# A gated delta rule with unnormalised keys, their norms as token scalars, and the decayed queries on VectorE

## The chip, the cores and the metric

One Trainium2 chip, program on all 8 cores; two cores share each batch row of four. The metric is device microseconds of the slowest core, the median over runs. In the text PE is TensorE, DVE is VectorE, ACT is ScalarE, POOL is GpSimd and SP is the engine that issues the weight loads.

## The reference, cut to what matters

The program is a stack of four layers. The change touches only the second, a gated delta rule (16 value heads, 8 key heads, 128 wide) with a packed four-bit MLP beside it.

```python
fused = silu(conv4(x @ w_qkv.T))                 # q, k: 8 heads; v: 16 heads
q, k = l2_norm(q), l2_norm(k)                    # t / sqrt(sum(t*t) + 1e-6)
beta, alpha = sigmoid(x @ w_beta.T), exp(-exp(log_A) * softplus(x @ w_alpha.T + dt_bias))
def step(Sm, (q_t, k_t, v_t, b_t, a_t)):         # q scaled by 128**-0.5
    Sm = Sm * a_t
    u = (v_t - k_t @ Sm) * b_t
    Sm = Sm + outer(k_t, u)
    return Sm, q_t @ Sm
out = (silu(x @ w_gate.T) * rms_norm(ctx)) @ w_out.T
```

## The kernel before

512 tokens are four chunks (c = 0 to 3) of 128. The 16 value heads are worked in four turns (`gi`) of four heads, which share two key heads (`KG` = 2). A turn has these parts, and each engine has its instructions written out by hand in one order, with semaphores between the engines:

- The head: `squares` sums the squares of the two key and two query tiles (feature by token) with a matmul of ones, ScalarE makes the inverse root with Ln and Exp in PSUM, DVE multiplies it in (`norm`). The gram products K K' and K Q' go to PSUM (`gram`), `build_l` multiplies K K' with the decays and the rate beta into L, `build_a` does the same with K Q' into A. `mlp_down` of the turn before (four of them) lies between.
- The first pair, chunks 0 and 1: (1 + L) is inverted in seven levels (`inverse`, s = 0 to 6). A level on TensorE is transposes of the first half (line 900, into X), a product with columns of L (904), other work in its middle (`middle_first`), the product of W and X (914), and work beside it (`beside_first`). On DVE a level is the masked W (1554 or 1559) and the subtraction into Ya, Yb or, in the last level, Y (1566, 1572); ScalarE copies X (1249) and the kept halves (1242). The other tiles' projections (`project`), convolutions (`conv`, three DVE instructions a tile), the gates (`project_gate`) and the building of L and A for chunks 2 and 3 lie in the middles and beside.
- The second pair, chunks 2 and 3: the same levels. In the middles is the MLP's `mlp_up`, beside them are the value transposes (`v_tok`) and the first two steps of the recurrence over chunks: `key_state`, `query_state`, `solve`, `read_and_grow`.
- The tail: the recurrence of chunks 2 and 3, the output norm and product, and the next turn's first four projections and convolutions.

G is the decay of a chunk's queries from its start; DVE clamps it (line 1545) and GpSimd multiplies the normalised queries in (`decayed_queries`, line 1403, sixteen products a turn in the first pair); `query_state` reads it. GpSimd also masks L and A, copies columns of L (`first_columns`) and, in the second pair and the tail, unpacks the MLP's weights (`finish_unit`, lines 219 to 229), whose codes DVE splits (`take_unit`, lines 198, 199) and ScalarE maps. SP issues the next turn's weights when the gates are projected (lines 807, 808), and the codes and scales (187, 188) behind a wait for the eighth convolution. The first `take_unit` of a turn waits for those.

## Time and profile before

| | us |
|---|---|
| median of 3 runs (lowest, highest) | 908.47 (906.65, 924.42) |
| the profiled execution, its own time | 907.29 |
| its span, slowest core (of 898.1 to 905.6) | 905.6 |
| PE busy | 787.9 (87%) |
| DVE busy | 639.2 (71%) |
| ACT busy | 484.7 (54%) |
| POOL busy | 282.7 (31%) |

The changed layer lies between some 145 and 652 us of the span. Busy time counts an instruction from start to end; rows that stand together are merged, with their number behind an x, and the end of a row overlaps the start of the next by about 0.1 us. A bracket is idle time ahead of the row and who ended it.

### The profile page before, as it was taken

What the parts mean: (1) busy time and instruction counts of PE and PEld (TensorE: products, weight loads), DVE (VectorE), ACT (ScalarE), POOL (GpSimd) and SP (SyncE); (2) the same over time, 40 slices, a digit from 0 to 9 for tenths busy, and PEclk for the clock granted to TensorE, in tenths of its full rate; (3) what the DMA queues carried; (4) which work ended last, traced back from release to release, by engine and by line L of the source; (5) the groups of instructions that cost most, each with busy time, mean ns of one, the idle gap of its engine ahead of it and who ended that gap; (6) DMA issues with size and microseconds to landing.
All of it is one profiled execution on the core that took longest, in us unless ns stands there. A gap on an engine that the chain in (4) does not pass through costs nothing. (4 is left out here: it accounts for less than half of the span.)

```text
span 905.6 us, 12476 instructions; the slowest of 8 cores (898.1 to 905.6 us)
## 1 busy us (share of the span) xinstructions
PE 787.9 (87%) x4083; PEld 589.9 (65%) x4083; DVE 639.2 (71%) x1429; ACT 484.7 (54%) x970; POOL 282.7 (31%) x354
## 2 busy tenths in 40 slices
PE   4589966489999899998899997999688999799998
PEld 2244434267986658966589765798455887667777
DVE  5999985697777786777877669765435666668862
ACT  4656613956567655578555695534333343345552
POOL 1164410449565463561636525500110000000000
PEclk9879996689999999999999999999878999799999
DMA  6000003002100003000030040000098400200000
GB/s 187 33 1 0 1 0 123 1 0 66 54 24 24 1 0 119 24 1 25 0 118 24 1 103 1 1 1 1 5 382 258 151 1 1 105 1 1 0 1 12
DMA packets 17439, 41.99 MB, mean 46 GB/s; under 512 B 7392, under 2 KB 8960, under 8 KB 15328
## 3 DMA queue, kind: packets, MB, share of 16 engines
q1 hardware_dynamic: 15712, 30.86, 11.2%
q0 software_dynamic: 1664, 10.34, 3.2%
q8 instruction: 33, 0.54, 0.2%
q14 instruction: 30, 0.25, 0.1%
HBM read 36.67 MB, written 0.26 MB: 41 GB/s over the span
## 5 line engine op out<-in xcount | busy, mean ns | idle before, releaser
L1511 DVE SCALAR_TENSOR_TENSOR dr_qkv<-bank,dr_cw,dr_qkv 128x511 f32<-128x511 f32 (+2 forms) x96 | 71.2, 747 | 7.3 <-ACT dr_qkv L1187 5.0
L1249 ACT ACTIVATE dr_X<-bank 128x256 f32<-128x256 f32 x96 | 36.1, 382 | 70.9 <-PE bank L900 70.8
L850 PE MATMUL bank<-xn_fm,dr_wq 128*128 128x512 f32 x128 | 63.3, 622 | 5.0 <-DVE dr_A L1542 5.0
L914 PEld LDWEIGHTS bank<-dr_W,dr_X 128*128 128x128 f32 x384 | 48.6, 192 | 22.1 <-DVE dr_W L1559 18.1
L914 PE MATMUL bank<-dr_W,dr_X 128*128 128x128 f32 x384 | 52.1, 279 | 11.6 <-DVE dr_W L1559 11.6
L508 POOL TENSOR_TENSOR ma_dbx<-ma_u,ma_b_row 128x512 f32<-128x512 f32 x32 | 43.1, 1352 | 54.5 <-DVE ma_h L610 35.2
L1417 POOL COPY dr_Lc<-dr_L 128x256 f32<-128x256 f32 x96 | 53.4, 607 | 8.6 <-PE bank L904 8.6
L1859 PE MATMUL bank<-e_part,e_w 128*128 128x512 f32 (+1 forms) x200 | 52.9, 408 | 0.8 <-DVE shared L2052 0.8
L327 PE MATMUL bank<-ma_hc,ident 128*128 128x512 f32 x64 | 37.0, 665 | 11.3 <-DVE ma_hc L575 11.3
L610 DVE TENSOR_TENSOR_SCAN ma_h<-ma_da,ma_dbx 128x512 f32<-128x512 f32 x32 | 45.6, 1424 | 1.5 <-POOL ma_dbx L508 0.4
L1859 PEld LDWEIGHTS bank<-e_part,e_w 128*128 128x128 f32 (+1 forms) x200 | 37.0, 194 | 8.9 <-DVE shared L2052 1.2
L1559 DVE TENSOR_TENSOR dr_W<-bank,dr_same 128x256 f32<-128x256 f32 x96 | 37.8, 417 | 6.2 <-PE bank L904 5.3
L1947 ACT ACTIVATE e_hp<-shared 128x512 fp32r<-128x512 f32 (+1 forms) x25 | 15.8, 632 | 47.6 <-DVE shared L2052 47.6
L850 PEld LDWEIGHTS bank<-xn_fm,dr_wq 128*128 128x128 f32 x128 | 23.8, 201 | 26.3 <-issue 19.9
L1390 POOL TENSOR_SCALAR_AFFINE_SELECT dr_L<-dr_L 128x512 f32<-128x512 f32 x16 | 10.1, 634 | 90.8 <-DVE dr_L L1529 90.8
L1572 DVE TENSOR_TENSOR dr_Yb<-dr_Ya,bank 128x256 f32<-128x256 f32 x48 | 20.2, 422 | 25.8 <-PE bank L914 25.2
L1052 PE MATMUL bank<-dr_wo,dr_o 128*128 128x256 f32 x128 | 31.1, 386 | 7.3 <-DVE s_mix L1664 3.1
L2306 POOL MEMSET mla_wv<- 128x512 f32 x1 | 0.5, 524 | 115.6 <-POOLq L49 115.6
L2049 DVE TENSOR_TENSOR shared<-shared,bank 128x512 f32<-128x512 f32 (+1 forms) x25 | 17.2, 687 | 24.7 <-PE bank L1859 23.5
L1885 PE MATMUL bank<-e_w,e_hp 128*128 128x256 f32 (+1 forms) x200 | 32.2, 306 | 1.0 <-DVE e_hp L2001 1.0
L954 PE MATMUL bank<-xn_fm,nv_wgt 128*128 128x256 f32 x128 | 32.9, 380 | 0.0
L1052 PEld LDWEIGHTS bank<-dr_wo,dr_o 128*128 128x128 f32 x128 | 23.4, 190 | 14.6 <-issue 6.5
(392 smaller groups left out, 2233.3 us busy)
## 6 DMA issues: line engine op xcount, KB each, us to landing
e_w<-in_e_w POOLq DMA_DIRECT2D x4, 1328.0 KB, 18.1
dr_wq<-in_dr_wq SPq DMA_DIRECT2D x4, 1024.0 KB, 6.8
e_w<-in_e_w POOLq DMA_DIRECT2D x1, 2560.0 KB, 27.0
e_w<-in_e_w SPq DMA_DIRECT2D x1, 2048.0 KB, 12.4
dr_wg<-in_dr_wg SPq DMA_DIRECT2D x4, 512.0 KB, 8.0
dr_wo<-in_dr_wo SPq DMA_DIRECT2D x4, 512.0 KB, 4.0
mla_wo<-in_mla_wo SPq DMA_DIRECT2D x1, 2048.0 KB, 11.3
mla_wqn<-in_mla_wqn SPq DMA_DIRECT2D x1, 1536.0 KB, 7.4
```

Of the source, the lines that this page charges most:

```text
L327: pe.matmul(y_ps[k][:], ident[:], hc[:, i % 4, :], start=(n == 0), stop=(n == NS - 1)).then_inc(sig["y_used"], 1)
L508: pool.tensor_tensor(dbx[:, i % 4, :], u[:, k, :], b_row[:, n % 3, :], ALU.mult).then_inc(sig["dbx"], 1)
L610: dve.tensor_tensor_scan(h[:, i % 2, :], da[:, i % DA, :], dbx[:, i % 4, :], 0.0, ALU.mult, ALU.add).then_inc(sig["h"], 1)
L850: last = pe.matmul(ps[TILE[i]][:], wq[:, k, i * P:(i + 1) * P], xn_fm[:, k, :], start=(k == 0), stop=(k == K2 - 1))
L914: last = pe.matmul(ps[WB[j]][:, HW + q * P:HW + (q + 1) * P], X[:, j, q, :], W[:, j, of_pair(q)], start=True, stop=True)
L954: last = pe.matmul(ps[MLP][:, n * HS:(n + 1) * HS], w_[:, gi % 2, k, f * P:(f + 1) * P], xn_fm[:, k, z_ * HS:(z_ + 1) * HS], start=(k == 0 ...
L1052: last = pe.matmul(out_cols, o[:, c % 2, h, :], wo[:, h, :], start=(h == 0), stop=(h == HG - 1))
L1249: act.activation(X[:, j].rearrange("p q n -> p (q n)"), ps[XB[j]][:, 0:HW], ACT.Copy).then_inc(sig["xt"], 1)
L1417: pool.tensor_copy(Lc[:, j, s - 1, :].rearrange("p (h n b) -> p h n b", h=HG, n=1 << s), L[:, c].rearrange("p h (b two n) -> p h two n b", ...
L1511: ins = dve.scalar_tensor_tensor(out=qkv[:, i, n:], in0=ps[TILE[i]][:, 0:S - n], scalar=cw[:, i, 3 - n:4 - n], in1=qkv[:, i, n:], op0=ALU. ...
L1559: dve.tensor_tensor(blocks(W[:, j]), blocks(ps[WB[j]][:, 0:HW]), bc(same[s - 1][:], 2, 1 << s), ALU.mult).then_inc(sig["w"], 1)
L1859: last = pe.matmul(ps[2 * (u % 2) + n][0:rows(u), :], l, r, start=(i == 0), stop=(i == len(terms) - 1))
```

## The change

The keys stay as the silu leaves them. ScalarE squares the turned keys (token by feature, `key_square`), DVE sums them to one number per token and head (`key_sums`), and 1 / (sum + eps) is multiplied into the rates of L and of the start state, and its root (`key_norms`, `value_rates`) into the rate of the values. Only the queries keep the norm of before. Since keys are turned in the head now, `k_tok` moves there from levels 5 and 6. `build_a(0)`, `build_a(1)`, the gram products that they need, and `mlp_down(3)` move behind level 0. Projections and gates move one level later, the fourth gate into the middle of level 6, and `conv(7)` behind level 6. `first_halves`, the kept halves of level 0, is done ahead of each pair. The decayed queries become two DVE instructions a chunk, which clamp and multiply at once, in levels 0, 2 and 5 of the second pair and in the tail. GpSimd's masks and column copies stand in another order.

```diff
+        kss, kr2, kr = (sb(n, [P, CH * KG]) for n in ("kss", "kr2", "kr"))
+        br2 = sb("br2", [P, NC])
...
-        ROW, GRAM = (1, 7, 2, 7), (0, 4, 5, 6)
+        ROW, GRAM, KQ = (1, 7, 7, 7), (0, 4, 5, 6), ((6, 0), (6, KG), (5, KG), (6, KG))
...
-        DOWN = (7, 1)
+        DOWN = lambda turn, t: (7, 1, 2, 7)[t] if turn < NG - 1 else (7, 1, 7, 1)[t]
...
         def middle_first(s):
 
             if s == 1:
+                pe.wait_ge(nv["acc"], at("acc", 0))
+                decay_rows(gi, 2)
+                project(4)
+            elif s == 2:
+                pe.wait_ge(sig["a0"], at("a0", 2))
                 gram(3, False)
                 gram(3, True).then_inc(sig["kk_ps"], 1)
-            elif s == 2:
+                pe.wait_ge(sig["e_row"], at("e_row", 3))
+                decay_rows(gi, 3)
+            elif s == 3:
                 pe.wait_ge(sig["a0"], at("a0", 3))
                 project(5)
-            elif s == 3:
+            elif s == 4:
                 pe.wait_ge(sig["conv"], at("conv", 5))
                 project(6)
-            elif s == 4:
+            elif s == 5:
                 pe.wait_ge(sig["a0"], at("a0", 4))
                 project(7)
-            elif s >= 5:
-                k_tok(s - 5)
+            elif s == 6:
+                project_gate(3)
 
         def beside_first(s):
 
             if s == 0:
-                decay_rows(gi, 3)
-                pe.wait_ge(sig["a0"], at("a0", 2))
-                project(4)
-            elif 2 <= s <= 5:
-                project_gate(s - 2)
+                if gi:
+                    mlp_down(gi - 1, 3)
+                pe.wait_ge(sig["norm"], at("norm", KG))
+                gram(0, True).then_inc(sig["kq_ps"], 1)
+                gram(1, True).then_inc(sig["kq_ps"], 1)
+                pe.wait_ge(sig["kt"], at("kt", 2))
+                gram(2, False)
+                gram(2, True).then_inc(sig["kk_ps"], 1)
+            elif 3 <= s <= 5:
+                project_gate(s - 3)
...
         pe.wait_ge(sig["e_row"], at("e_row", 2))
-        for i in range(QK):
-            if gi and i % 2 == 0:
-                mlp_down(gi - 1, i // 2)
-            squares(i)
+        if gi:
+            mlp_down(gi - 1, 0)
+        k_tok(0)
+        k_tok(1)
+        if gi:
+            mlp_down(gi - 1, 1)
+        gram(0, False).then_inc(sig["kk_ps"], 1)
+        squares(2)
+        pe.wait_ge(sig["kt"], at("kt", 1))
+        gram(1, False).then_inc(sig["kk_ps"], 1)
         if gi:
             mlp_down(gi - 1, 2)
-            mlp_down(gi - 1, 3)
-        if gi:
-            pe.wait_ge(sig["y"], at("y", 0))
-        decay_rows(gi, 2)
-        pe.wait_ge(sig["norm"], at("norm", KG))
-        gram(0, False).then_inc(sig["kk_ps"], 1)
-        pe.wait_ge(sig["norm"], at("norm", QK))
-        gram(1, False)
-        gram(1, True).then_inc(sig["kk_ps"], 1)
-        pe.wait_ge(sig["l0"], at("l0", 1))
-        gram(0, True).then_inc(sig["kq_ps"], 1)
-        gram(2, False)
-        gram(2, True).then_inc(sig["kk_ps"], 1)
-
-        pe.wait_ge(sig["e_row"], at("e_row", 3))
-        pe.wait_ge(nv["acc"], at("acc", 0))
+        squares(3)
+        pe.wait_ge(sig["l0"], at("l0", 2))
...
+        def key_square(n):
+
+            act.wait_ge(sig["kt_ps"], at("kt_ps", n + 1))
+            if gi and n == 1:
+                act.wait_ge(sig["dst"], at("dst", 0))
+            act.activation(flat((R, kd)[n]), ps[KT[n]][:], ACT.Square).then_inc(sig["ksq"], 1)
+
+        def key_norms():
+
+            act.wait_ge(sig["kss"], at("kss", 1))
+            st.link(act.activation(kr[:], kss[:], ACT.Ln, bias=eps[:, 0:1]))
+            act.activation(kr[:], kr[:], ACT.Exp, scale=-0.5).then_inc(sig["rk"], 1)
...
+            silu(0)
+            silu(1)
+            first_halves()
+        silu(2)
+        key_square(0)
+        key_square(1)
+        silu(3)
+        square(2)
+        k_tok(0)
+        square(3)
+        k_tok(1)
...
+        key_norms()
+
         def beside_first(s):
             if gi == 0 and 1 <= s <= NU - NEXT:
                 unpack_unit(act, packed, 0, NEXT + s - 1)
-            if s <= 1:
-                decays(gi, 3, (s,))
             if s == 1:
+                decays(gi, 2)
                 tap(4)
             elif s == 2:
+                decays(gi, 3)
+            elif s == 3:
                 tap(5)
                 silu(4)
-            elif s == 3:
+            elif s == 4:
+                tap(6)
                 gate(0)
-                tap(6)
-            elif s == 4:
+            elif s == 5:
                 silu(5)
                 gate(1)
                 tap(7)
-            elif s == 5:
+            elif s == 6:
                 silu(6)
                 gate(2)
-                k_tok(0)
-            elif s == 6:
+                gate(3)
...
-        triangles((0, 1))
+        lower(0)
+        lower(1)
         first_columns(0)
-        triangles((2, 3))
-        decayed_queries((0, 1))
-        decayed_queries((2, 3))
+        upper(0)
+        upper(1)
+        lower(2)
+        upper(2)
+        lower(3)
+        upper(3)
...
+        def decayed_queries(c):
+
+            dve.wait_ge(sig["dcol"], at("dcol", c + 1))
+            for k in range(KG):
+                hh = slice(2 * k, 2 * k + 2)
+                last = dve.scalar_tensor_tensor(out=G[:, c, hh, :], in0=G[:, c, hh, :], scalar=LEAST,
+                                                in1=bc(qkv[:, KG + k, c * P:(c + 1) * P], 1, 2), op0=ALU.max, op1=ALU.mult)
+            last.then_inc(sig["qg"], 1)
...
+                if gi:
+                    sum_down(gi - 1, 3)
+                build_a(0)
+                build_a(1)
+            elif s == 1:
                 build_l(2)
-            elif s == 1:
+            elif s == 2:
                 build_a(2)
                 conv(4)
-            elif s == 2:
+            elif s == 3:
                 build_l(3)
                 build_a(3)
-            elif s <= 5:
-                conv(s + 2)
+            else:
+                conv(s + 1)
...
+                decayed_queries(0)
             elif s == 1:
                 residue(0)
                 decayed_keys(0)
+            elif s == 2:
+                decayed_queries(1)
+            elif s == 5:
+                decayed_queries(2)
...
+        def key_sums():
+
+            for n in range(2):
+                dve.wait_ge(sig["ksq"], at("ksq", n + 1))
+                ins = dve.tensor_reduce(kss[:, n * HG:(n + 1) * HG], (R, kd)[n][:], AX_X, ALU.add)
+                if n == 0:
+                    st.mark(ins)
+                else:
+                    ins.then_inc(sig["kss"], 1)
+            dve.wait_ge(sig["kss"], at("kss", 1))
+            st.wait()
+            st.link(dve.tensor_scalar(kr2[:], kss[:], 1e-6, None, ALU.add))
+            st.link(dve.reciprocal(kr2[:], kr2[:]))
+            st.link(dve.tensor_tensor(of_key(br2[:]), of_key(be), bc(kr2[:], 2, 2), ALU.mult))
+            st.mark(dve.tensor_tensor(of_key(nbg[:, gi, :]), of_key(nbg[:, gi, :]), bc(kr2[:], 2, 2), ALU.mult))
+
+        def value_rates():
+
+            dve.wait_ge(sig["rk"], at("rk", 1))
+            st.link(dve.tensor_tensor(of_key(be), of_key(be), bc(kr[:], 2, 2), ALU.mult))
...
+        key_sums()
         if gi:
             sum_down(gi - 1, 0)
+        build_l(0)
+        if gi:
             sum_down(gi - 1, 1)
-        norm(0)
-        norm(1)
+        build_l(1)
         if gi:
             sum_down(gi - 1, 2)
         norm(2)
         norm(3)
-        if gi:
-            sum_down(gi - 1, 3)
-        build_l(0)
-        build_l(1)
-        build_a(0)
-        build_a(1)
...
         gated(1)
+        decayed_queries(3)
```

TensorE at the head of the second turn, before: `L966` is `mlp_down`, `L942` squares, `L868` decay rows, `L876` gram, `L890` the transposes of L, `L850` a projection, `L900` level 1.

```order
L966 MATMUL bank<-nv_wdn,nv_hid 128x256 x4
L942 MATMUL bank<-dr_sq,ones 128x512 x2
L966 MATMUL bank<-nv_wdn,nv_hid 128x256 x4
L942 MATMUL bank<-dr_sq,ones 128x512 x2
L966 MATMUL bank<-nv_wdn,nv_hid 128x256 x8
L868 MATMUL bank<-dr_crow,partb 128x128 x4
L876 MATMUL bank<-dr_qkv 128x128 x12
L890 MATMUL bank<-ident,dr_L 128x128 x8
L868 MATMUL bank<-dr_crow,partb 128x128 x4
L850 MATMUL bank<-xn_fm,dr_wq 128x512 x2
L900 MATMUL bank<-ident,dr_Ya 128x128 x2
```

The same place now, with `L973` for `mlp_down`, `L930` the key transposes, `L881` gram, `L945` squares, `L897` the transposes of L, `L905` level 1:

```order
L973 MATMUL bank<-nv_wdn,nv_hid 128x256 x4
L930 MATMUL bank<-ident,dr_qkv 128x128 x8
L973 MATMUL bank<-nv_wdn,nv_hid 128x256 x4
L881 MATMUL bank<-dr_qkv 128x128 x2
L945 MATMUL bank<-dr_sq,ones 128x512
L881 MATMUL bank<-dr_qkv 128x128 x2
L973 MATMUL bank<-nv_wdn,nv_hid 128x256 x4
L945 MATMUL bank<-dr_sq,ones 128x512
L897 MATMUL bank<-ident,dr_L 128x128 x8
L973 MATMUL bank<-nv_wdn,nv_hid 128x256 x4
L881 MATMUL bank<-dr_qkv 128x128 x8
L905 MATMUL bank<-ident,dr_Ya 128x128 x2
```

Two of four squares are gone, L is turned ahead of the last `mlp_down` and of eight of the twelve gram products, and decay rows and the projection have left this place for the middle of level 1.

TensorE at the end of the first pair (levels 5 and 6), before and then now: `L861`, now `L865`, is a gate, `L925` the key transposes, `L914`, now `L919`, the product of W and X.

```order
L904 MATMUL bank<-dr_Ya,dr_Lc 128x128 x2
L925 MATMUL bank<-ident,dr_qkv 128x128 x4
L914 MATMUL bank<-dr_W,dr_X 128x128 x4
L861 MATMUL bank<-xn_fm,dr_wg 128x512 x2
L900 MATMUL bank<-ident,dr_Yb 128x128 x2
L904 MATMUL bank<-dr_Yb,dr_Lc 128x128 x2
```

```order
L909 MATMUL bank<-dr_Ya,dr_Lc 128x128 x2
L854 MATMUL bank<-xn_fm,dr_wq 128x512 x2
L919 MATMUL bank<-dr_W,dr_X 128x128 x4
L865 MATMUL bank<-xn_fm,dr_wg 128x512 x2
L905 MATMUL bank<-ident,dr_Yb 128x128 x2
L909 MATMUL bank<-dr_Yb,dr_Lc 128x128 x2
L905 MATMUL bank<-ident,dr_Yb 128x128 x2
L909 MATMUL bank<-dr_Yb,dr_Lc 128x128 x2
L865 MATMUL bank<-xn_fm,dr_wg 128x512 x2
L919 MATMUL bank<-dr_W,dr_X 128x128 x4
L897 MATMUL bank<-ident,dr_L 128x128 x8
```

A projection takes the place of the key transposes in level 5 (and of those in level 6 a gate, which now stands in front of the last product of W and X).

DVE in level 5 of the second pair, before and then now: `L1580`, now `L1611`, is the MLP's product, `L1559`, now `L1590`, the W of level 6, `L1572`, now `L1603`, its subtraction.

```order
L1580 TENSOR_TENSOR nv_hid<-nv_ge,bank 128x256
L198 TENSOR_SCALAR nv_m<-nv_code 128x512
L199 TENSOR_SCALAR nv_sg<-nv_code 128x512
L1559 TENSOR_TENSOR dr_W<-bank,dr_same 128x256 x2
L1572 TENSOR_TENSOR dr_Y<-dr_Yb,bank 128x4x64 x2
```

```order
L1611 TENSOR_TENSOR nv_hid<-nv_ge,bank 128x256
L1574 SCALAR_TENSOR_TENSOR dr_G<-dr_G,dr_qkv 128x256 x2
L198 TENSOR_SCALAR nv_m<-nv_code 128x512
L199 TENSOR_SCALAR nv_sg<-nv_code 128x512
L1590 TENSOR_TENSOR dr_W<-bank,dr_same 128x256 x2
L1603 TENSOR_TENSOR dr_Y<-dr_Yb,bank 128x4x64 x2
```

The decayed queries of chunk 2 stand between the MLP's product and the splitting of the codes.

## Rows read from the trace of the kernel before

**Rows 1.** Windows: busy us (instructions) by engine, clock, DMA; second turn's stages, last turn's second pair.

```profile
290.50:310.30 19.80, 17.34 (x86) 12.28 (x84) 15.25 (x40) 15.10 (x30) 3.85 (x6) 1.00 0.06 23
310.30:342.30 32.00, 28.82 (x165) 20.47 (x164) 26.11 (x59) 17.92 (x40) 21.11 (x43) 1.00 0.03 4
342.30:383.20 40.90, 39.21 (x280) 36.56 (x281) 29.43 (x68) 21.40 (x49) 18.66 (x16) 1.00 0.23 76
383.20:411.50 28.30, 26.28 (x130) 18.89 (x129) 19.07 (x36) 21.69 (x40) 16.59 (x14) 1.00 0.02 7
...
583.00:624.00 41.00, 40.51 (x288) 37.81 (x287) 23.98 (x61) 17.64 (x41) 0.00 (x0) 1.00 0.01 2
```

**Rows 2.** Timeline (start, us, engine) of the second turn's head, then groups by form.

```profile
292.26 2.04 PE L942 MATMUL bank<-dr_sq,ones 128*128 128x512 f32 x4
...
289.36 4.53 DVE L1511 SCALAR_TENSOR_TENSOR dr_qkv<-bank,dr_cw,dr_qkv 128x511 f32<-128x511 f32 x6
...
295.50 1.28 ACT L1289 ACT_TABLE_LOAD   x1
...
303.32 0.88 DVE L1529 TENSOR_SCALAR dr_L<-dr_L,dr_be_all 128x128 f32<-128x128 f32 x4
...
309.33 1.77 DVE L1566 TENSOR_TENSOR dr_Ya<-ident,dr_W 128x256 f32<-128x256 f32 x2
...
L2437 DVE TENSOR_REDUCE mla_nm<-bank 128x1 f32<-128x512 f32 x16 | 11.1, 692 | 2.8 <-PE bank L2204 2.4
...
L112 DVE RECIPROCAL ln_rstd<-ln_std 128x4 f32<-128x4 f32 x4 | 0.7, 177 | 1.5 <-ACT ln_std L125 1.5
```

**Rows 3.** Timeline of the second turn, end of the first pair.

```profile
337.53 1.98 PE L861 MATMUL bank<-xn_fm,dr_wg 128*128 128x512 f32 x4 [0.36 <-ACT dr_gt L1210]
339.35 0.38 PE L900 MATMUL bank<-ident,dr_Yb 128*128 128x128 f32 x2
...
337.54 2.31 DVE L1511 SCALAR_TENSOR_TENSOR dr_qkv<-bank,dr_cw,dr_qkv 128x511 f32<-128x511 f32 x3
...
341.76 0.87 DVE L1572 TENSOR_TENSOR dr_Y<-dr_Yb,bank 128x256 f32<-128x256 f32 x2 [0.46 <-PE bank L914]
...
341.85 0.59 ACT L1210 ACTIVATE dr_gt<-bank 128x512 f32<-128x512 f32 x1
```

**Rows 4.** Timeline: start of the second pair, SP's issues, and the same product one turn later.

```profile
347.40 0.38 PE L900 MATMUL bank<-ident,dr_Ya 128*128 128x128 f32 x2
...
351.78 1.16 PE L914 MATMUL bank<-dr_W,dr_X 128*128 128x128 f32 x8 [1.16 <-DVE dr_W L1559]
...
350.63 0.43 DVE L198 TENSOR_SCALAR nv_m<-nv_code 128x512 int32<-128x512 int32 x1 [2.05 <-DMA shared<-in_nv_gate_s]
...
339.60 0.33 SPq L807 DMA_DIRECT2D dr_wq<-in_dr_wq  x1
...
342.54 0.45 SPq L188 DMA_DIRECT2D shared<-in_nv_gate_s  x1
...
471.39 1.05 PE L914 MATMUL bank<-dr_W,dr_X 128*128 128x128 f32 x8
```

**Rows 5.** Timeline of level 5 and the tail; then all of a line (ns min/median/max, first to last).

```profile
375.64 1.25 DVE L198 TENSOR_SCALAR nv_m<-nv_code 128x512 int32<-128x512 int32 x1
376.82 1.49 DVE L199 TENSOR_SCALAR nv_sg<-nv_code 128x512 int32<-128x512 int32 x1
...
378.73 1.13 PE L914 MATMUL bank<-dr_W,dr_X 128*128 128x128 f32 x8
...
393.06 1.97 PE L1052 MATMUL bank<-dr_wo,dr_o 128*128 128x256 f32 x8 [1.54 <-DVE s_mix L1664]
...
L1618 DVE TENSOR_TENSOR dr_kd<-dr_ktok,dr_dcol x12: 682/719/1714, 233.9 to 626.0; 128x512 f32<-128x512 f32 x12
...
L1403 POOL TENSOR_TENSOR dr_G<-dr_G,dr_qkv x64: 445/457/468, 205.5 to 572.2; 128x128 f32<-128x128 f32 x64
...
L1012 PE MATMUL bank<-dr_G,dr_state x128: 272/275/276, 232.7 to 635.1; 128*128 128x128 f32 x128
```

More of the change, by code:

```diff
@@ L689, in delta_rule_and_mlp @@
         pre = signals(nc, ctx, "dp", "load na z az ez w lz r sp la cum ecum crow part order")
-        sig = signals(nc, ctx, "dr", "wq_in wg_in cw_in wo_in proj gproj tap0 conv silu gate sq ss rn norm kt_ps kt vt_ps vt d_ps kk_ps kq_ps e_row g l0 a0 "
-                                     "dcol l a qg lc w_ps w dy_ps xt_ps xt xy kept ks r u_ps u qs o_ps o1 osq oss orn o3 kd dst s y_ps y order porder")
+        sig = signals(nc, ctx, "dr", "wq_in wg_in cw_in wo_in proj gproj tap0 conv silu gate sq ss rn norm kt_ps kt vt_ps vt d_ps kk_ps kq_ps e_row l0 a0 "
+                                     "dcol l a qg ksq kss rk lc w_ps w dy_ps xt_ps xt xy kept ks r u_ps u qs o_ps o1 osq oss orn o3 kd dst s y_ps y order porder")
         nv = packed["sig"]
@@ L874, in gram @@
                         cc, base = slice(c * P, (c + 1) * P), KG if queries else 0
+                        bank, to = KQ[c] if queries else (GRAM[c], 0)
                         for h in range(KG):
-                            last = pe.matmul(ps[GRAM[c]][:, (base + h) * P:(base + h + 1) * P], qkv[:, h, cc], qkv[:, base + h, cc],
+                            last = pe.matmul(ps[bank][:, (to + h) * P:(to + h + 1) * P], qkv[:, h, cc], qkv[:, base + h, cc],
                                              start=True, stop=True)
@@ L919, in k_tok @@
                     def k_tok(n):
-                        pe.wait_ge(sig["conv"], at("conv", QK + n + 2))
+                        pe.wait_ge(sig["silu"], at("silu", KG))
                         for c in (2 * n, 2 * n + 1):
@@ L1231, in gelu, with first_halves @@
                         act.activation(ge[:, j % 2, :], ps[MLP][:, 0:HS], ACT.Gelu_apprx_tanh).then_inc(nv["gelu"], 1)
+                    def first_halves():
+                        for j in range(2):
+                            new = level(1, j).rearrange("p b (h r) -> p b h r", h=HG)[:, :, :, 0:HC // 2]
+                            act.activation(new, one_of_two(0), ACT.Copy).then_inc(sig["kept"], 1)
                     def inverse(pair, beside):
@@ L1239, in keep @@
                                     act.wait_ge(sig["u_ps"], counts(gi - 1)("u_ps", 2 * pair + j + 1))
-                                old = one_of_two(0) if s == 0 else source(level(s, j)[:, 0], s)
-                                new = level(1, j).rearrange("p b (h r) -> p b h r", h=HG)[:, :, :, 0:HC // 2] if s == 0 else kept(s, 2 * pair + j, False)
-                                act.activation(new, old, ACT.Copy).then_inc(sig["kept"], 1)
-                        keep(0)
+                                act.activation(kept(s, 2 * pair + j, False), source(level(s, j)[:, 0], s), ACT.Copy).then_inc(sig["kept"], 1)
                         beside(0)
@@ L1584, in sum_down @@
                         dve.wait_ge(nv["down"], counts(turn)("down", t + 1))
-                        y = ps[DOWN[t % 2]][:, 0:D]
+                        y = ps[DOWN(turn, t)][:, 0:D]
                         if turn == 0:
@@ L1606, in v_tok @@
                     def v_tok(c):
+                        if c == 0:
+                            value_rates()
                         dve.wait_ge(sig["vt_ps"], at("vt_ps", c + 1))
```

100 lines of the change are left out of this document (42 added, 58 removed).

## The prediction, made blind

> **What bounds the kernel now.** I read the windows of one turn by stage first [rows 1], then the timeline engine by engine. The layer that changes runs four turns of about 120 us, one after the other. In each of the four stages of the second turn TensorE is busy 88, 90, 96 and 93% of the time [rows 1], so TensorE is the bound, and what a change can give is either TensorE work taken away or TensorE waits closed. In the head (290.5 to 310.3) and in the first pair (to 342.3) there is room of some 2.5 and 3.2 us; in the second pair 1.7, in the tail 2.0. The reader is to see that DVE, too, is busy 77 and 82% in the first two stages: it is the second bound, and in the head the chain norm, build_l, build_a, first subtraction runs through it.
>
> **The head.** What goes from TensorE is two of the four `squares` matmuls: a row of x4 is two squares, since each takes two passes, and has 2.04 us with its pipelined end [rows 2]; the next row of its engine starts 1.9 or 1.7 us later, so one is 0.86 at best and two are 1.7 us a turn. ScalarE loses two Ln and two Exp but gains two squares of the turned keys and earlier `k_tok` copies. The new chain of the second turn, laid out from these rows: the convolutions end at 293.9 [rows 2], plus 0.3 because `silu(1)` now stands ahead of `tap(3)`: 294.2. DVE then does a memset of 0.5, two reductions of 128x512 (nearest row 0.69, less the overlap of 0.1) [rows 2], and four small linked operations at 0.2 (the row of 128x4 takes 0.18) [rows 2]: 296.8. Two times `sum_down` (0.33) and `build_l` (1.57, of which the four scalings are 0.88 [rows 2]) end at 300.6. ScalarE follows at some 0.6 an operation of 128x512 [rows 3], and with the table load of 1.28 [rows 2] its Ln and Exp for the queries are done at 301.3; two `norm` (0.6 each) end at 302.2. The mask of 0.67 follows, and the first subtraction `dr_Ya` starts at 302.9, against 309.33 [rows 2]. The head gains **6.4 us**. The cover is thin: the norms end 0.3 us after TensorE has the turned L ready, so a key chain that is 1 us slower costs about 0.7.
>
> **The first pair gives part of it back.** The work did not vanish, it moved between the levels. Before, the second halves of levels 1 to 6 start 5.7, 6.0, 5.7, 5.7, 4.4 and 5.0 us after one another, from 309.33 to 341.76 [rows 2, 3]. Now level 1 carries `mlp_down(3)`, four gram products more, both `build_a` (0.94 each) and `project(4)`: 6.4. Levels 2 and 3 are lighter (3.7 and 5.2), level 4 is TensorE's 1.33 + 1.72 + 0.89 + 1.72 = 5.65 as before. Level 5 gets `project(7)` with a gate: 6.1. Level 6 gets `project_gate(3)` in its middle, and that waits for ScalarE's `gate(2)`, which stands behind both X copies, the kept halves and a silu. In the trace of before that row of ScalarE begins 2.5 us after the level's first transposes and ends 3.1 after (339.35 to 342.44) [rows 3]; TensorE needs only 1.3 for transposes and products. So TensorE waits 1.8 us and the level takes 7.6. Sum 34.6 against 32.4: `dr_Y` of level 6 starts at 337.5 instead of 341.76 [rows 3]. **4.2 us** are left.
>
> **The start of the second pair.** `conv(7)`, 2.23 us a tile [rows 3], now stands behind level 6 on DVE and ends at 340.45, where it used to end at 339.8. `silu(7)`, the table load for gelu and the first gelu follow on ScalarE, and the value transposes on TensorE wait for that silu. The level's first transposes come at 344.65 against 347.40 [rows 4]: 2.75 us left. `value_rates` adds 0.2 and the decayed queries of chunk 0 add 0.7 to DVE, under TensorE's `mlp_up(1)` that runs to 347.7. The new W product starts at 347.9 against 351.78 [rows 4], **3.9 us** earlier in the second turn, because the 2.05 us that DVE waits there for the codes [rows 4] would go too. In the third turn that product starts 59.9 us after the stage border 411.5, in the second 61.3 after 290.5 [rows 1, 4]: the DMA wait is not in it, and the gain is **2.6**. I take 2.6 for the first turn and 2.7 for the last.
>
> The codes need a word, since their issue follows `conv(7)`. The weights of the next turn are issued at 339.60 and the scales at 342.54; they land at 350.6 [rows 4], behind 1.5 MB of weights. With the gates done at 336.9 instead of 339.2 the weights start 2.4 us earlier while the codes are issued 0.7 later. I take a landing near 346 to 347, just in time.
>
> **GpSimd's relief is worth nothing.** Its sixteen products a turn at 0.457 us [rows 5] are 7.3 us, but in the first turn they start at 205.5 and are first read by TensorE at 232.7 [rows 5], and the columns of L that it copies next wait for TensorE anyway.
>
> **The decayed queries on DVE are what costs.** Each chunk is two instructions of 128x256 with both tensors in SBUF, in place of one clamp of 0.42. Alone a pair takes about 0.75 (the key product of 128x512 has a shortest of 0.68) [rows 5]. Beside GpSimd's dequantisation such work is longer: the same row has 1.71 at most, and the two code instructions in level 5 take 1.25 and 1.49 in place of 0.42 each [rows 5]. Chunk 0 is in the sum already. Chunk 1 comes in level 2 beside 1.1 us of DVE slack and an idle GpSimd: nothing. Chunk 2 comes in level 5 right ahead of those two code instructions; W then starts at 378.23 and TensorE at 378.73 with nothing to spare [rows 5], so its whole cost is on the path. Chunk 3 comes in the tail ahead of `add(0)`, for which TensorE already waits 1.54 us at 393.06 [rows 5]: on the path too. The floor is 0.7 a chunk, the ceiling one whole GpSimd operation for each instruction, 3.4 a chunk. I take 1.7, nearest to the key product's 1.71 and a little under the 2.0 by which two code instructions stretch: **3.4 us a turn** in the three turns with units to unpack. In the last turn's second pair GpSimd is idle and DVE busy 58% of the time [rows 1]: nothing.
>
> The trace shows DVE rows with two SBUF inputs stretched by 0.35 to 1.0 us, not in proportion to their size. The Trainium skill ("SBUF — State Buffer", Who interferes with whom) says that a VectorE instruction with two SBUF inputs and a GpSimd instruction that reads SBUF hold the shared port for a whole instruction, whichever is second waiting until the other ends. It speaks against this change; by it alone the pair would cost up to the ceiling, which is the second rival below.
>
> **The sum.** Turns one to four: 2.6 - 3.4, 3.9 - 3.4, 2.6 - 3.4, 2.7: -0.8 + 0.5 - 0.8 + 2.7 = 1.6 us faster. The profiled execution took 907.3 us, 1.7 more than its span; 1.6 off is 905.7. The median of the runs is 1.2 higher, so 906.9 by that base. I put **906.3 us**.
>
> **Rivals.**
> 1. *Cheap queries.* GpSimd's operations and the two instructions miss each other, and a chunk costs 0.75: 6 x 0.75 = 4.5 against gains of 11.8, 7.3 us faster, **900 us**. For it: the key product has a median of 0.72 over twelve. Against: the code instructions in exactly those two places are stretched in each turn.
> 2. *Blocked queries, slower.* Each of the two instructions waits out one GpSimd product of some 1.3 us and takes 0.37 itself: 3.4 a chunk, 6 x 3.4 = 20.4 against 11.8, 8.6 us slower, **916 us**. It decides from 2.0 us a chunk on. The place is level 5 of the second pair and the tail after `gated(1)`. For it: 1.49 in the rows. Against: the wait of one instruction is only the rest of a GpSimd one, and DVE's two then clear the way for the codes behind them.
> 3. *Late codes, slower.* The codes land as long after `conv(7)` as they do now (10.8 us). They then come 0.7 later than now: the second turn loses its 3.9 and 0.7 more, the first the same 0.7, the third 1.1, only the last keeps its 2.7. With the queries that is 10 us slower, **917 us**. Against it: the transfers run one behind the other, and the weights ahead start earlier.
> 4. *No stall for gate(3).* If ScalarE is earlier than I have it, level 6 keeps up to 1.8 us a turn more: **899 us**. For it speaks nothing but that I model one copy after another.
>
> **How the numbers follow.** Forecast (902 to 911 us) 0.55; cheap queries 0.17; blocked 0.13; late codes 0.08; no stall 0.04; something else 0.03. The 8 in 10 go from 898 to 916. Two per cent, 18 us, is about what a measurement of this kernel can tell from no change, and 4.5 us a turn are reached by no case on either side without a second one: faster 0.02, within 0.95, slower 0.03.
>
> **What the new profile would show.** Head: the first `dr_Ya` of the second turn some 12.4 us after the first `mlp_down`, where it was 18.8. First pair: TensorE's fourth gate product waiting about 1.8 us for ScalarE's gate. DVE without a wait for the codes in the second turn. The six collisions: `dr_G` on DVE at 0.37 an instruction in the last turn and over 0.8 in level 5 of the others. PE busy less by about 7 us. The prediction is wrong if DVE still waits for the codes, if `dr_G` is 0.37 everywhere, or if the small linked operations of the key chain hold L back beyond 302.

## The result: 0.7% slower, and the profile after

The changed kernel takes 914.52 us (median of 20 runs), the kernel before 908.17 in runs beside it. The ratio is 1.0074, with a 95% interval of 1.0055 to 1.0093. The forecast was 906.3 us with a range of 898 to 916, so the time is in the range and the sign is wrong: slower, by more than the interval. The profiled execution of the changed kernel has a span of 914.1 us on core 7; over the eight cores the spans average 910.2 us, before 902.0. In some executions, whatever the kernel, the cores of one die or both show a lower granted clock and the time is some per cent longer; the ratios and intervals here leave these out.

The first view is the page of the profile: busy time, and TensorE's granted clock in tenths over 40 slices.

```profile
PE 788.0 (86%) x4067; PEld 592.1 (65%) x4067; DVE 642.5 (70%) x1465; ACT 477.2 (52%) x962; POOL 255.8 (28%) x290
...
PEclk9989997699999999989999999999979999799999
```

TensorE has 16 instructions fewer (4067 for 4083), and is busy as long as before (787.9). So something else made its work longer. The view by stages says where. It is the second turn again, the same stages as [rows 1] (window, length, then busy us of PE, PEld, DVE, ACT and POOL, clock, DMA share, GB/s):

```profile
293.80:307.10 13.30, 12.25 (x65) 9.76 (x64) 12.65 (x33) 9.78 (x18) 3.96 (x7) 1.00 0.08 34
307.10:341.40 34.30, 31.42 (x183) 22.30 (x181) 23.75 (x63) 20.58 (x49) 14.12 (x27) 1.00 0.00 0
341.40:387.10 45.70, 39.52 (x280) 36.35 (x281) 34.40 (x78) 20.98 (x48) 18.82 (x16) 1.00 0.24 71
387.10:420.00 32.90, 29.13 (x130) 20.97 (x129) 20.86 (x38) 22.76 (x42) 16.75 (x14) 0.90 0.02 4
```

Head and first pair together are 4.2 us shorter than in [rows 1]. The second pair is 4.8 us longer with the same 280 TensorE instructions, and the tail 4.6 us longer with the same 130, at a mean clock of 0.90, where [rows 1] has 1.00. I take the two halves of the turn in order.

The head and the end of the first pair, the rows that answer to [rows 2, 3]:

```profile
293.78 1.89 PE L973 MATMUL bank<-nv_wdn,nv_hid 128*128 128x256 f32 x8
297.82 0.63 DVE L1745 TENSOR_REDUCE dr_kss<-dr_R 128x4 f32<-128x512 f32 x1
298.37 0.67 DVE L1745 TENSOR_REDUCE dr_kss<-dr_kd 128x4 f32<-128x512 f32 x1
300.06 1.28 ACT L1323 ACT_TABLE_LOAD   x1
306.06 0.61 DVE L1597 TENSOR_TENSOR dr_Ya<-ident,dr_W 128x256 f32<-128x256 f32 x1
...
338.34 1.98 PE L865 MATMUL bank<-xn_fm,dr_wg 128*128 128x512 f32 x4 [1.64 <-ACT dr_gt L1233]
340.81 0.87 DVE L1603 TENSOR_TENSOR dr_Y<-dr_Yb,bank 128x256 f32<-128x256 f32 x2 [3.64 <-PE bank L919]
```

The first subtraction starts 12.28 us after the first `mlp_down` (forecast 12.4), the fourth gate product waits 1.64 us for ScalarE (forecast 1.8), and level 6 ends 4.19 us earlier than before (forecast 4.2). Up to here the forecast holds to 0.2 us.

The start of the second pair, which answers to [rows 4]:

```profile
340.41 0.33 SPq L811 DMA_DIRECT2D dr_wq<-in_dr_wq  x1
344.78 0.43 SPq L188 DMA_DIRECT2D shared<-in_nv_gate_s  x1
348.14 0.38 PE L905 MATMUL bank<-ident,dr_Ya 128*128 128x128 f32 x2
349.24 0.75 DVE L1574 SCALAR_TENSOR_TENSOR dr_G<-dr_G,dr_qkv 128x256 f32<-128x256 f32 x2
352.89 0.43 DVE L198 TENSOR_SCALAR nv_m<-nv_code 128x512 int32<-128x512 int32 x1 [2.90 <-DMA shared<-in_nv_gate_s]
354.04 1.16 PE L919 MATMUL bank<-dr_W,dr_X 128*128 128x128 f32 x8 [2.67 <-DVE dr_W L1590]
```

The transposes of level 1 come 2.5 us earlier than before (forecast 2.75). The decayed queries of chunk 0 take 0.75, then VectorE waits 2.90 us for the codes, and TensorE 2.67. The scales land 8.1 us after their issue, as in [rows 4]; their issue is 1.0 us earlier by the turn's clock, and the landing too. The forecast had it 4 us earlier. The equal 8.1 us of these two cores is chance: over the eight cores, in the second and third turns, it is 5.7 to 9.2 us before (7.2 on average) and 5.4 to 8.1 now (6.6), and the landing comes 1.1 us earlier on average.

Level 5 of the second pair, which answers to the first three of [rows 5], with GpSimd beside it:

```profile
377.89 2.65 DVE L1574 SCALAR_TENSOR_TENSOR dr_G<-dr_G,dr_qkv 128x256 f32<-128x256 f32 x2
380.47 1.49 DVE L198 TENSOR_SCALAR nv_m<-nv_code 128x512 int32<-128x512 int32 x1
381.88 0.41 DVE L199 TENSOR_SCALAR nv_sg<-nv_code 128x512 int32<-128x512 int32 x1
382.68 1.16 PE L919 MATMUL bank<-dr_W,dr_X 128*128 128x128 f32 x8 [1.54 <-DVE dr_W L1590]
...
378.81 1.45 POOL L225 TENSOR_TENSOR shared<-shared 128x512 f32<-128x512 f32 x1
```

The pair has 2.65 us where it takes 0.75 alone. But the second code instruction behind it is at 0.41, where it had 1.49 before [rows 5]. From the start of these four to W it is 4.32 us, where [rows 5] have 2.59 for two: the chunk costs 1.73 (forecast 1.7), and TensorE, which waited for nothing there, waits 1.54.

The tail, and TensorE's clock in it (first timeline, then windows), and the same two windows of the kernel before:

```profile
394.46 2.11 DVE L1574 SCALAR_TENSOR_TENSOR dr_G<-dr_G,dr_qkv 128x256 f32<-128x256 f32 x2
396.50 1.48 DVE L198 TENSOR_SCALAR nv_m<-nv_code 128x512 int32<-128x512 int32 x1
397.90 0.41 DVE L199 TENSOR_SCALAR nv_sg<-nv_code 128x512 int32<-128x512 int32 x1
398.24 0.41 DVE L1702 TENSOR_TENSOR s_mix<-s_mix,bank 128x256 f32<-128x256 f32 x1
398.79 3.75 PE L1071 MATMUL bank<-dr_wo,dr_o 128*128 128x256 f32 x8 [3.28 <-DVE s_mix L1702]
402.34 1.91 PE L1021 MATMUL bank<-dr_state,dr_qkv 128*128 128x256 f32 x4
...
395.00:399.00 4.00, 0.72 (x6) 0.56 (x5) 4.00 (x7) 1.96 (x5) 3.29 (x3) 0.83 0.00 0
399.00:403.00 4.00, 4.00 (x10) 3.19 (x11) 3.02 (x6) 1.20 (x3) 2.57 (x2) 0.50 0.00 0
403.00:407.00 4.00, 4.00 (x24) 3.16 (x24) 1.45 (x5) 0.75 (x2) 3.19 (x4) 0.81 0.02 6
```

```profile
391.00:395.00 4.00, 2.46 (x14) 2.10 (x13) 4.00 (x10) 3.17 (x6) 3.51 (x4) 1.00 0.00 0
395.00:399.00 4.00, 4.00 (x28) 3.17 (x27) 2.66 (x7) 1.28 (x3) 3.78 (x4) 1.00 0.01 4
```

This is what the forecast did not have. The chunk's price on VectorE is again as forecast: `add(0)` (line 1702) starts 3.78 us after VectorE is done with `gated(1)` instead of 2.03, which is 1.75 us more. But it comes on top of a wait that was there: TensorE's output product waited 1.54 us [rows 5] and now waits 3.28 in one piece. After that the granted clock is 0.50 of full, 1.2 instead of 2.4 GHz, and the product of eight takes 3.75 us instead of 1.97, the next 1.91 instead of 1.03. Over all eight cores and the first three turns the clock is at half behind this wait in 23 of 24 tails (16 times for a short stretch, 7 times for one twice as long), and in none of 24 before, where it stays at 1.00 through all four turns' inner work, 454 us on end. From the second output product to the third it is 9.92 us before, 11.6 with the short stretch and 12.8 with the long one: 1.7 and 2.8 us each.

### The profile page after: what moved, and what is told of

Same layout as the page of the kernel before. It is cut to its first block and busy times, and to the rows that moved or that the text cites. A ratio compares the mean times of both kernels' runs of the same rounds, so it can differ in the third digit from the quotient of the medians.

```text
span 914.1 us, 12387 instructions; the slowest of 8 cores (905.3 to 914.1 us)
## 1 busy us (share of the span) xinstructions
PE 788.0 (86%) x4067; PEld 592.1 (65%) x4067; DVE 642.5 (70%) x1465; ACT 477.2 (52%) x962; POOL 255.8 (28%) x290
## 5 line engine op out<-in xcount | busy, mean ns | idle before, releaser
L919 PEld LDWEIGHTS bank<-dr_W,dr_X 128*128 128x128 f32 x384 | 49.2, 191 | 25.5 <-DVE dr_W L1590 16.9
L919 PE MATMUL bank<-dr_W,dr_X 128*128 128x128 f32 x384 | 51.7, 278 | 11.6 <-DVE dr_W L1590 11.6
L1921 PE MATMUL bank<-e_part,e_w 128*128 128x512 f32 (+1 forms) x200 | 52.7, 407 | 0.4 <-DVE shared L2114 0.4
L1071 PE MATMUL bank<-dr_wo,dr_o 128*128 128x256 f32 x128 | 35.4, 425 | 12.5 <-DVE s_mix L1702 6.6
L1603 DVE TENSOR_TENSOR dr_Yb<-dr_Ya,bank 128x256 f32<-128x256 f32 x48 | 20.2, 421 | 31.4 <-PE bank L919 30.8
L1590 DVE TENSOR_TENSOR dr_W<-bank,dr_same 128x256 f32<-128x256 f32 x96 | 37.0, 416 | 3.8 <-PE bank L909 3.3
L1071 PEld LDWEIGHTS bank<-dr_wo,dr_o 128*128 128x128 f32 x128 | 25.9, 210 | 20.7 <-issue 11.8
L865 PE MATMUL bank<-xn_fm,dr_wg 128*128 128x512 f32 x64 | 30.9, 606 | 8.1 <-ACT dr_gt L1233 8.1
L957 PE MATMUL bank<-xn_fm,nv_wup 128*128 128x256 f32 x128 | 32.8, 379 | 0.0
```

What stands on the lines that cost most here:

```text
L919: last = pe.matmul(ps[WB[j]][:, HW + q * P:HW + (q + 1) * P], X[:, j, q, :], W[:, j, of_pair(q)], start=True, stop=True)
L957: last = pe.matmul(ps[MLP][:, n * HS:(n + 1) * HS], w_[:, gi % 2, k, f * P:(f + 1) * P], xn_fm[:, k, z_ * HS:(z_ + 1) * HS], start=(k == 0 ...
L1071: last = pe.matmul(out_cols, o[:, c % 2, h, :], wo[:, h, :], start=(h == 0), stop=(h == HG - 1))
L1590: dve.tensor_tensor(blocks(W[:, j]), blocks(ps[WB[j]][:, 0:HW]), bc(same[s - 1][:], 2, 1 << s), ALU.mult).then_inc(sig["w"], 1)
L1921: last = pe.matmul(ps[2 * (u % 2) + n][0:rows(u), :], l, r, start=(i == 0), stop=(i == len(terms) - 1))
```

## The experiments

Two causes were put against each other: the clock in the tail (clock theory), and the codes that land late (codes theory). The times are medians. Each ratio is to the kernel before, run beside it: median 907.65 us for the first four rows, 907.68 for the next four and 906.67 for the last three.

| run | us | ratio, 95% interval |
|---|---|---|
| chunk 3's queries out of the tail | 904.79 | 0.9960 (0.9947 to 0.9974) |
| keys' part alone | 901.2, from the ratio | 0.9929 (0.9912 to 0.9945) |
| queries' part alone | 914.83 | 1.0092 (1.0073 to 1.0112) |
| wait filled, twelve | 913.85 | 1.0075 (1.0056 to 1.0095) |
| wait filled, six | 908.69 | 1.0006 (0.9972 to 1.0039) |
| half a dose in the tail | 910.58 | 1.0026 (0.9995 to 1.0056) |
| codes early | 908.75 | 1.0007 (0.9970 to 1.0045) |
| chunks 2 and 3 moved, codes early | 894.48 | 0.9831 (0.9783 to 0.9879) |
| the same, `add(0)` first | 890.22 | 0.9820 (0.9803 to 0.9836) |
| kernel before, codes early | 904.89 | 0.9980 (0.9969 to 0.9991) |
| keys' part alone, codes early | 895.86 | 0.9885 (0.9868 to 0.9901) |

What decides lies in the turns. I measure them between two issues of the output weights by SyncE, which stand at each turn's border; the second and third turns have the same work. The last two columns are over eight cores and the first three turns.

| kernel | second turn, us | third turn, us | tails at half clock | longest wait for codes, us |
|---|---|---|---|---|
| before | 119.5 to 121.3 | 119.5 to 120.3 | 0 | 2.41 |
| changed | 122.8 to 126.2 | 122.6 to 123.7 | 23 of 24 | 2.90 |
| chunk 3 out of the tail | 119.3 to 122.8 | 119.0 to 120.4 | 0 | 2.32 |
| keys alone | 117.7 to 121.9 | 117.3 to 118.9 | 0 | 3.13 |
| queries alone | 122.6 to 123.9 | 122.6 to 124.8 | 19 | 1.81 |
| filled, twelve | 122.9 to 126.5 | 122.3 to 124.0 | 0 | 2.79 |
| filled, six | 120.8 to 122.2 | 120.6 to 122.7 | 0 | 2.12 |
| half a dose | 120.1 to 124.6 | 121.0 to 122.9 | 16 | 2.50 |
| codes early | 120.5 or 122.2 | 120.5 or 122.2 | 17 | 0 |
| 2, 3 moved, codes early | 117.0 | 117.0 | 0 | 0 |
| the same, `add(0)` first | 115.9 to 116.0 | 115.9 to 116.0 | 0 | 0 |
| before, codes early | 119.5 to 119.6 | 119.5 to 119.6 | 0 | 0 |
| keys alone, codes early | 117.3 to 117.7 | 117.3 to 117.7 | 0 | 0 |

Every row of this table is one profiled execution, and the wait for the codes is not the same in each. How much later than with early codes the second pair's level 1 starts, summed over the three turns and averaged over the cores, says how much: 4.1 us for the changed kernel, 1.5 before, 3.1 with chunk 3 out of the tail, 2.8 for the keys alone, 0.7 for the queries alone, 3.8 and 3.0 with the wait filled by twelve and by six, 2.7 with half a dose, and at most 0.1 in the five runs with early codes. Differences of mean spans below hold to about 1 us for that reason.

**Chunk 3's queries out of the tail.** In `inverse` of VectorE, between W and the wait for TensorE:

```diff
+                            if pair == 1 and s == 3:
+                                decayed_queries(3)
...
                     gated(1)
-                    decayed_queries(3)
```

`query_state(2)` then waits for all four chunks.

> The changed kernel with one step moved: the decayed queries of chunk 3 are made on VectorE in level 3 of the second pair, between W and the wait for TensorE's product (an idle gap of 1.64 us in the trace of the changed kernel, with GpSimd idle too), and not in the tail. Clock theory: in the tail the two instructions push add(0) back by 1.64 us, TensorE then waits 3.28 us in one piece instead of 1.54, and its granted clock falls to half, which costs another 1.7 to 2.9 us; without them three turns get back 3.3 to 4.5 us each, 10 to 13 us off 914.5: 902 to 905 us, and no stretch at half clock in the tails. Codes theory (the loss sits in codes that land late, and the queries cost what was forecast, 1.7 us a chunk): 5 us off, 909 to 910 us.

Measured: 904.79 us. The output product waits 1.54 again and runs at full clock:

```profile
359.43 0.75 DVE L1574 SCALAR_TENSOR_TENSOR dr_G<-dr_G,dr_qkv 128x256 f32<-128x256 f32 x2
...
392.88 1.96 PE L1071 MATMUL bank<-dr_wo,dr_o 128*128 128x256 f32 x8 [1.54 <-DVE s_mix L1704]
```

The mean span falls by 11.0 us. Three times 1.75 is 5.2, and the wait for the codes is 1.0 shorter; some 4.8 are left for the clock, for which the count of stretches says 5.9. What the codes theory gave for this run, 5 us, falls short by half.

**The keys' part alone.** VectorE's clamp of G back in `build_a`, and `decayed_queries` on GpSimd behind `upper(3)`.

> The change without its second half: the keys stay unnormalised, but GpSimd makes the decayed queries in the first pair as in the kernel before, with VectorE's clamp. Clock theory: the turns keep what they have at the second pair's first product, 1.8 us, and lose nothing later; the last turn keeps 3: 8 to 9 us faster than before, 899 to 901 us. Codes theory: the codes still land as late, the first three turns gain nothing, 905 to 906 us. By the forecast's own terms, 11.8 us faster, 896 us.

Measured: a ratio of 0.9929, which is 901.2 us, just above the 899 to 901 of the clock theory. The clock is at full in all tails, and the shortest turns take 117.3 us. But the second turn still goes up to 121.9, on the cores where VectorE waits 2.8 to 3.1 us for the codes (on two of these three the clock falls to half behind the wait as well): the codes theory is not wrong, it is only not the whole.

**The queries' part alone.** The kernel before, with `decayed_queries(0)` to `(3)` on VectorE at the change's places.

> The other half alone: the kernel before, with the decayed queries on VectorE at the four places of the change and none on GpSimd. Clock theory: 1.7 us in level 6 of the second pair, 1.64 us of a longer wait in the tail and 1.7 to 2.9 us of half clock behind it, in each of three turns: 15 to 19 us slower, 923 to 927 us, with a stretch at half clock in each of three tails. Codes theory, and the forecast's price of 1.7 us a chunk: 10 us slower, 918 us, clock at full in the tails.

Measured: 914.83 us, and both numbers are missed. The tails are as the clock theory has them: 19 of 24 at half clock, with this row on core 0:

```profile
399.36 3.41 PE L1052 MATMUL bank<-dr_wo,dr_o 128*128 128x256 f32 x8 [3.28 <-DVE s_mix L1660]
```

But the first half of the turn is quicker. The subtraction of level 1 starts 24.7 us after the border instead of 26.0, that of level 6 at 51.0 instead of 52.7, that of the second pair's level 1 at 60.3 instead of 62.1. So 1.8 us a turn come back, and 2.6 in the last. The first 1.1 us of it are there at the first subtraction, which starts 19.2 us after the border instead of 20.3: in the kernel before, two clamps of G stand ahead of it.

```profile
306.62 0.42 DVE L1545 TENSOR_SCALAR dr_G<-dr_G 128x512 f32<-128x512 f32 x1
...
308.33 0.42 DVE L1545 TENSOR_SCALAR dr_G<-dr_G 128x512 f32<-128x512 f32 x1
```

Where the rest comes from was not looked into. Three turns of 1.73 + 1.75, 4.6 us of clock (15 short stretches, 4 long ones, over eight cores), less 3 x 1.8 and 2.6, are 7.0, or 6.2 with the 0.8 that the wait for the codes is shorter; the mean span rose by 6.7.

**The wait filled.** Throwaway products into bank 7 ahead of `out(1)`:

```diff
                     read_and_grow(2)
+                    if more:
+                        pe.wait_ge(nv["h"], at("h", 2 * NF))
+                        for _ in range(12):
+                            pe.matmul(ps[MLP][:, 0:D], ident[:], wo[:, 0, :], start=True, stop=True)
                     out(1)
```

> The changed kernel with twelve throwaway products of 128x256 on TensorE (into a bank that nobody reads) between the chunk's reads and the second output product of the tail, where TensorE waits 3.28 us for add(0). They take some 2.6 us of that wait and delay nothing. Clock theory: the wait stays as long on the clock, but TensorE's granted clock no longer falls, and 1.7 to 2.9 us come back in each of three turns: 5 to 9 us off 914.5, 906 to 909 us. Codes theory: no change, 914 us.

Measured: 913.85 us, no better, though no tail is at half clock. The rows say why: twelve products are 24 in the trace and last 5.35 us, so TensorE reaches `out(1)` 107.3 us after the border in the second turn and 106.2 in the third, as a mean of the cores, instead of 105.5 and 104.7. It loses 1.5 to 1.8 us a turn, most of what the clock gives. By time alone it looked like the end of the clock theory; it was a wrong size. Hence the next:

> As the run with the filled wait, but with six throwaway products instead of twelve: twelve were 24 rows and 5.35 us, longer than the wait of 3.28 us, so TensorE came to its second output product 1.8 us too late; six are 2.7 us and fit. Clock theory: the clock stays at full in the tails, the product starts 104.3 us after the turn's border and takes 1.9 instead of 3.6 us, and 1.7 us or more come back in each of three turns: 907 to 909.5 us. Against it (the clock costs nothing, what follows waits for something else): 914 us.

Measured: 908.69 us, in the expected range. VectorE's part is unchanged, TensorE's product runs at full clock:

```profile
388.55 2.12 DVE L1578 SCALAR_TENSOR_TENSOR dr_G<-dr_G,dr_qkv 128x256 f32<-128x256 f32 x2
389.43 2.76 PE L1141 MATMUL bank<-dr_wo,ident 128*128 128x256 f32 x12
392.89 1.97 PE L1071 MATMUL bank<-dr_wo,dr_o 128*128 128x256 f32 x8 [0.71 <-DVE s_mix L1706]
```

The mean span is 6.3 us below the changed kernel's, 1.1 of it by a shorter wait for the codes. This run removes neither the wait nor its cause, only the idleness, so it is what shows the clock as a cost of its own.

**Half a dose.** `decayed_queries(3, (0,))` in level 3, `decayed_queries(3, (1,))` in the tail.

> The changed kernel with one of the two instructions of chunk 3's decayed queries in level 3 of the second pair and the other still in the tail: a half dose. VectorE's code instructions behind it stretch as they did without it, so add(0) should come about 0.4 us later than in the kernel before and TensorE wait about 2.0 us. Clock theory with a wait that is short enough: clock at full in the tails, 3 to 4 us a turn less than the change, 903 to 906 us. If half the dose already brings half clock: 1.3 us a turn less, 910 to 911 us.

Measured: 910.58 us. The wait is 2.95 us, not 2.0:

```profile
389.93 0.70 DVE L1574 SCALAR_TENSOR_TENSOR dr_G<-dr_G,dr_qkv 128x256 f32<-128x256 f32 x1
390.55 1.49 DVE L198 TENSOR_SCALAR nv_m<-nv_code 128x512 int32<-128x512 int32 x1
391.96 1.48 DVE L199 TENSOR_SCALAR nv_sg<-nv_code 128x512 int32<-128x512 int32 x1
393.92 3.43 PE L1071 MATMUL bank<-dr_wo,dr_o 128*128 128x256 f32 x8 [2.94 <-DVE s_mix L1705]
```

Both code instructions now stretch beside a GpSimd one (in the changed kernel one of them has 0.41), so half the dose costs 1.4 of 1.75 us. The clock fell in 16 of 24 tails. The price of an instruction here hangs on where it lands between GpSimd's, not on its length.

**Codes early.**

```diff
+                    for i in range(2):
+                        load_codes(sp, packed, d, NK * (gi + 1) + i)
                     sp.wait_ge(sig["proj"], at("proj", CT))
...
-                    for i in range(NK):
-                        load_codes(sp, packed, d, NK * (gi + 1) + i)
+                    load_codes(sp, packed, d, NK * (gi + 1) + 2)
```

> The changed kernel with SyncE's order changed: the first two units' codes and scales of the next turn are issued ahead of the waits for the projections and of the weights, not behind conv(7) and the short convolution weights. Codes theory: the first subtraction of the second pair's level 1 starts at 59.6 us after the turn's border as it does in the last turn, where it is now 61.5 and 60.7 in the second and third: 4 to 5 us off in three turns, 909.5 to 910.5 us, no wait for a DMA on VectorE. If only the clock in the tail is at fault: no change, 914 us.

Measured: 908.75 us, 0.8 below the range of the codes theory. The mean span is 6.5 us lower; 2.0 of these are half clock that came less often and for shorter here (15 short stretches and 2 long ones). No wait for a DMA on VectorE in any core, and the first subtraction of the second pair's level 1 at 59.6 us in every turn. The turns now take only two values, 120.5 and 122.2 us, and the longer one is each time a turn with a tail at half clock: 1.7 us for one short stretch, free of everything else.

**Both taken away.** Chunks 2 and 3 both in level 3, codes early.

> The changed kernel with both suspects taken away: the decayed queries of chunks 2 and 3 in level 3 of the second pair (two pairs of 0.75 us in a gap of 1.64), and the codes issued early. Both theories together: chunk 3 out of the tail gave 904.8; 1.7 us a turn less in level 6 for chunk 2, and 4 to 5 us for the codes: 895 us, 1.4% faster than before. If the gap is not free of GpSimd (its copies of L's columns), W's product of level 4 moves back instead, and 897 to 899 us are left.

Measured: 894.48 us. Every second and third turn on every core takes 117.0 us. The four instructions cost nothing where they now stand:

```profile
355.88 1.42 DVE L1575 SCALAR_TENSOR_TENSOR dr_G<-dr_G,dr_qkv 128x256 f32<-128x256 f32 x4
356.48 1.05 PE L920 MATMUL bank<-dr_W,dr_X 128*128 128x128 f32 x8
```

**And `add(0)` first.** `add(0)` and `grow(2)` ahead of `take_unit(4)`.

> The last run's kernel (queries of chunks 2 and 3 in level 3, codes early) with one more step in the tail: add(0) and grow(2) stand ahead of the two code instructions of the fifth unit on VectorE. TensorE's second output product then no longer waits 1.54 us, and the key product behind it finds the state ready: up to 1.5 us a turn in three turns, 890 us against 894.5. Against it: GpSimd's fifth unit starts 1.5 us later, and the first down product of the next turn waits for the sixth, which now ends 2.3 us ahead of it; if that is used up, 894 us.

Measured: 890.22 us, 1.8% under the kernel before. `out(1)` has no wait (first row below), but a turn gains 1.05 us and not 1.5: the query product two steps on now waits 0.46 for `gate(2)`, which stands behind the moved code instructions. GpSimd holds nothing back.

```profile
383.79 1.89 PE L1072 MATMUL bank<-dr_wo,dr_o 128*128 128x256 f32 x8
...
387.00 1.13 PE L1032 MATMUL bank<-dr_G,dr_state 128*128 128x128 f32 x8 [0.46 <-DVE dr_o L1690]
```

**Two controls.**

> Control: the kernel before, with the codes issued early and nothing else. On its eight cores the wait for the codes is 0 to 1.5 us in the first turn, 0 to 2.4 in the second and 0 to 1.4 in the third. Codes theory: the turns come to 119.5 us on all cores, 1.5 to 3 us off 907.7: 904.5 to 906.5. The codes are then a weakness of both kernels that the change makes larger. If the wait were put down wrongly and something else came last: 907.7.

> The keys' part alone (queries on GpSimd in the first pair) with the codes early. Its turns without a wait for a DMA were 117.4 to 117.7 us; with it all should be: 2 to 4 us off 901.2, 897 to 899 us. Set beside 894.5 for the queries on VectorE in level 3 it says what moving the queries is worth where nothing collides: 0.4 to 0.7 us a turn by the level-6 products of the two traces (48.5 against 48.9 to 49.2), 2 to 4 us in all. If moving them is worth nothing in a good place either, both come to 894.5.

Measured: 904.89 us, in the expected range, and 895.86, 1.1 us below it. The kernel before loses 1.9 us of mean span to the codes as well. Between the keys alone with early codes and the run that has the queries in level 3, mean spans of 892.2 and 890.1, there are 2.1 us, the low end of what moving the queries was expected to be worth in a free place.

## Why the forecast was wrong

**Right: the head, the first pair, the stall for the gate.** 12.28 us for 12.4, 4.19 for 4.2, 1.64 for 1.8. With the codes early the second pair starts 2.5 us earlier than before, for which the forecast had 2.6, and the last turn gains 3.0 (span after its border, mean of cores) where it had 2.7.

**Right: the price of the queries on VectorE.** 1.73 us in level 5 and 1.75 in the tail against 1.7. A single one of the two goes from 0.41 to 1.49 beside a GpSimd product of 1.45, but what the pair waits out, the code instructions behind it need not, so the price is less than the sum of the waits. The Trainium skill ("SBUF — State Buffer", Who interferes with whom) says that a VectorE instruction with two SBUF inputs contends with a GpSimd instruction that reads SBUF. The trace agrees, with those 1.49 us. Neither *cheap queries* nor *blocked queries* came about.

**Wrong: the codes.** The step was "I take a landing near 346 to 347, just in time". They landed at 352.9, which is 59.1 us after the first `mlp_down` against 60.1 before. The forecast noted that the weights start 2.4 us earlier and let the codes follow them; what counts is the codes' own issue behind `conv(7)`. Over the cores and the second and third turns it came 0.5 us earlier on average, and the stretch from it to the landing became 0.6 shorter, although the weights were issued 2.4 us earlier. This was the third rival in kind, at 0.08. Its cost by the run with codes early, cleared of the clock: 4.5 us of mean span, of which the kernel before pays 1.9 too. VectorE's delays added up say 4.1 and 1.5.

**Wrong, and the larger part: the tail.** The step was "Chunk 3 comes in the tail ahead of `add(0)`, for which TensorE already waits 1.54 us at 393.06: on the path too", priced at 1.7 for VectorE's time alone. That row was the warning, read only for its sign. In the tails a wait of 3.28 us is followed by half clock in 59 of 72 cases (three kernels), one of 2.95 in 16 of 24, one of 1.54 in none of 144 (six kernels). It costs 5.9 us of mean span (16 x 1.7 + 7 x 2.8 over eight cores), and 5.2 by the filled wait (6.3 less 1.1 for the codes). No rival had it. The Trainium skill ("TensorE: Matmul & The Clock Gate", HAM oscillation) describes this for a matmul kernel whose TensorE waits for a transfer between bursts: the clock goes down in each wait, and the next burst starts at the slow clock. The trace agrees in kind, with a granted clock of 0.50 behind the wait and 3.75 us for a product of 1.97.

**Slightly wrong: "GpSimd's relief is worth nothing".** With normalised keys, taking the queries out of the first pair gives 1.8 us a turn, at least in part because the clamps leave the head's chain; with unnormalised keys it gives 0.3 to 0.7, by 117.0 against 117.3 to 117.7.

**The account.** Without codes' waits and half clock a turn of the changed kernel takes 120.5 us against 119.5: 1.0 slower, where the forecast's 2.6 - 3.4 says 0.8. Three such turns and 3.0 from the last come to nothing, for the 1.6 us gained in the forecast. Add 5.9 for the clock and 4.5 - 1.9 for the codes: 8.5; measured 8.2. The same prices give the other runs: chunk 3 out of the tail 5.9 + 3 x 1.75 = 11.1 (11.0 measured), both taken away 5.9 + 4.5 + 3 x 1.75 + 3 x 1.73 = 20.8 (20.1 measured). That 914.52 us lies within the forecast's range all the same is luck: the range reached up to 916 for dearer queries, and these cost what was forecast.

**The check on busy time.** "PE busy less by about 7 us" was missed: the squares went, and half clock made the rest longer. On core 7 two long stretches and a short one add 2 x 2.8 + 1.7 = 7.3.

Not settled is why the clock falls behind some waits and not behind others of equal length in the same kernel. Shorter waits than these were followed by half clock too: at the second pair's first product of W and X, where TensorE waits for VectorE and VectorE for the codes, 14 waits of 1.8 to 2.7 us stand in the traces of all runs, and 7 of them are followed by it. The 2.67 us of the changed kernel shown above is one of the other 7. No run here varied that.

## What to carry to other kernels

Before you put work on an engine that TensorE waits for, add its price to the wait that is already there, and look at the length of the whole: here 1.75 us on top of 1.54 cost 3.5 to 4.6. In these kernels the codes' landing moved with their own issue, so find what a transfer's queue waits for and issue what needs no wait ahead of what does; here that was worth some 4 us. Where an engine shares its way with another, move small work to a stretch in which the other is idle: the same four instructions cost 3.5 us a turn in one place and nothing in another.
